# One of the gathered tiles of 128 rows in each round of the first layer is made by column copies from a transposed x in SBUF

## The edit

In layer 0, from round 5 of 49 on, the last tile of block 0 of each round is no longer gathered by GpSimd. x is loaded once and turned on TensorE in the first four rounds into `xT` (96 partitions x 12,500 nodes) in SBUF, in the space of layer 1's sums. For each of the 128 edges of the tile one column of `xT` is copied into `xgT` (96 x 128), by an instruction whose address comes from a register: 28 columns by VectorE behind each of the four blocks of a round, 16 by ScalarE. TensorE turns `xgT` back, ScalarE copies it to `gy`, and VectorE joins it. The dense part of layer 0 reads `xT` and the sums in two accumulated matmuls, in place of a load, a turn and VectorE's `input0`. The transposes of the next block's edge attributes come after the aggregation on TensorE. The memzero of layer 1's sums moves from the start of the kernel to the stage between the layers.

```diff
+    COL_FROM = 5
+    DVE_COLS = (28, 28, 28, 28)
+    ACT_COLS = P - sum(DVE_COLS)
+    XT_TILES = -(-N // P)
+    XT_GROUPS = -(-XT_TILES // HALF)
+    XT_ROUNDS = -(-XT_GROUPS // (2 * RING))
+    XT_LOAD = TILES
+    XT_LOADS = -(-XT_TILES // XT_LOAD)
+    XT_SLOTS = 5
...
+        xT = aggB
         row_tbl = spare[D:D + 1, 0:ROUNDS * P].bitcast(i32)
+        col_tbl = spare[D + 1:D + 2, 0:ROUNDS * P].bitcast(i32)
...
+        xgT = sb("xgT", [D, P])
+        xgT_bytes = xgT[:, :].bitcast(u8)
+        gy = sb("gy", [P, D])
...
+        class SingleColumns:
+
+            def __init__(self, eng, copy, name):
+                self.eng, self.copy, self.name, self.issued = eng, copy, name, 0
+            def issue(self, r, first, count, done):
+                self.issued += 1
+                at = [self.eng.alloc_register(f"{self.name}_col{self.issued}_{n}") for n in range(count)]
+                self.eng.load(at, col_tbl[0:1, ds(r * P + first, count)])
+                for k in range(count):
+                    col = self.eng.snap(at[k], True, min_val=0, max_val=(N - 1) * 4)
+                    last = self.copy(xgT_bytes[:, (first + k) * 4:(first + k + 1) * 4], xT_bytes[:, ds(col, 4)])
+                last.then_inc(done, 1)
...
+                for table, source, u in ((row_tbl, row_src, ROW_U), (col_tbl, col_src, 0)):
+                    nb = len(range(u, end, RING))
+                    sp.dma_start(table[0:1, r0 * P:(r0 + nb) * P].rearrange("o (b e) -> o b e", e=P),
+                                 source[u:end:RING, m, :]).then_inc(row_tbl_in, 16)
...
+            def load_x(k):
+                if k >= XT_SLOTS:
+                    sp.wait_ge(xs_turned, 2 * (k - XT_SLOTS + 1))
+                else:
+                    sp.wait_ge(rows_cast, 4)
+                    sp.wait_ge(row_src_cast, 4)
+                n0 = k * XT_LOAD * P
+                full = min(XT_LOAD, (N - n0) // P)
+                sp.dma_start(xs[:, k % XT_SLOTS, 0:full, :],
+                             x[n0:n0 + full * P, :].rearrange("(j p) d -> p j d", p=P)).then_inc(xs_in[k % XT_SLOTS], 16)
+                rest = min(N, n0 + XT_LOAD * P) - n0 - full * P
+                if rest:
+                    sp.dma_start(xs[0:rest, k % XT_SLOTS, full, :], x[N - rest:N, :]).then_inc(xs_in[k % XT_SLOTS], 16)
...
-                        for j in range(TILES - (u == ROW_U)):
+                        for j in range(TILES - (u == ROW_U or (u == 0 and columns))):
...
+            gather(0, x, 0, COL_FROM, False)
+            gather(0, x, COL_FROM, ROUNDS, True)
...
+                if columns is not None:
+                    pe.wait_ge(xg_dve, columns * len(DVE_COLS) + (1 - COL_FROM) * len(DVE_COLS))
+                    pe.wait_ge(xg_act, columns + (1 - COL_FROM))
+                    nc.tensor.transpose(ps_xg, xgT[:, :], ident[0:D, 0:D])
...
+            def turn_x(n):
+                k, half = n // 2, n % 2
+                tiles = range(n * HALF, min((n + 1) * HALF, XT_TILES))
+                pe.wait_ge(xs_in[k % XT_SLOTS], 16 * (k // XT_SLOTS + 1) + 16 * ((k + 1) * XT_LOAD * P > N))
+                if n >= 2:
+                    pe.wait_ge(xT_ready, n - 1)
+                for j, tile in enumerate(tiles):
+                    rows = min(P, N - tile * P)
+                    last = nc.tensor.transpose(ps_xT[half][0:D, j * P:j * P + rows],
+                                               xs[0:rows, k % XT_SLOTS, half * HALF + j, :], ident[0:rows, 0:rows])
+                last.then_inc(xs_turned, 1)
...
-                pe.wait_ge(ck_in_ready, n + 1)
+            def chunk_first_product(layer, c, n, groups=XT_GROUPS):
+
                 pe.wait_ge(ck_mid_ready, n + 1)
                 to = ps_ck[0:D, 0:CHUNK]
                 if layer == 0:
-                    nc.tensor.matmul(to, W1_s[:, :], ck_in[:, :], start=True, stop=True).then_inc(ck_mid_made, 1)
+                    pe.wait_ge(xT_ready, groups)
+                    pe.wait_ge(ck_out_ready, n + 1)
+                    nc.tensor.matmul(to, W1_s[:, :], xT[:, chunk_cols(c)], start=True, stop=False)
+                    nc.tensor.matmul(to, W1_s[:, :], aggA[:, chunk_cols(c)], start=False, stop=True).then_inc(ck_mid_made, 1)
...
-                        for n in range(1, ahead + 2):
+                        for n in range(1, ahead + 1):
                             stage_of(t, u, n)
                         aggregate(u, s, *rounds.reach(u), messages_ready)
-                        if u < 3:
+                        stage_of(t, u, ahead + 1)
+                        if layer == 0 and isinstance(t, int):
+                            for n in range(2 * (t * RING + u), min(2 * (t * RING + u + 1), XT_GROUPS)):
+                                turn_x(n)
...
-            nc.scalar.memzero(aggB[:, :]).then_inc(tables_zeroed, 1)
...
+                if columns is not None:
+                    act.wait_ge(gy_free, columns + (1 - COL_FROM))
+                    act.sem_inc(act_waited, 1)
+                    nc.scalar.copy(gy[:, :], ps_xg).then_inc(gy_in, 1)
...
+            def keep_x(n):
+                size = min(HALF * P, N - n * HALF * P)
+                act.wait_ge(xs_turned, n + 1)
+                nc.scalar.copy(xT[:, n * HALF * P:n * HALF * P + size], ps_xT[n % 2][0:D, 0:size]).then_inc(xT_ready, 1)
...
+                        if layer == 0 and u == 1 and not final and not (isinstance(t, int) and t + 1 < COL_FROM):
+                            act.wait_ge(eaT_made, t * RING + (RING + 1))
+                            act.sem_inc(act_waited, 1)
+                            single_columns.issue(t + 1, P - ACT_COLS, ACT_COLS, xg_act)
+                        if layer == 0 and isinstance(t, int):
+                            for n in range(2 * (t * RING + u), min(2 * (t * RING + u + 1), XT_GROUPS)):
+                                keep_x(n)
...
+            act.wait_ge(ck_mid_made, CHUNKS + 1)
+            act.wait_ge(xg_dve, (ROUNDS - COL_FROM) * len(DVE_COLS))
+            nc.scalar.memzero(aggB).then_inc(aggB_zeroed, 1)
...
-            def input0(c, n):
-                dve.wait_ge(ck_turned, n + 1)
-                dve.wait_ge(ck_mid_made, n + 1)
-                nc.vector.tensor_tensor(ck_in[:, :].rearrange("d (p k) -> d k p", k=KN),
-                                        ps_ck[0:D, 0:CHUNK].rearrange("d (k p) -> d k p", k=KN),
-                                        aggA[:, chunk_cols(c)].rearrange("d (p k) -> d k p", k=KN),
-                                        ALU.add).then_inc(ck_in_ready, 1)
...
+                        by_columns = layer == 0 and u == 0 and h == 1 and not (plain or (isinstance(t, int) and t < COL_FROM))
+                        by_rows = u == ROW_U and h == 1
+                        tiles = HALF - (by_rows or by_columns)
+                        full = HALF if u == 0 and h == 1 else tiles
                         dve.wait_ge(feat_made, s * 2 + (RING + h + 1))
-                        dve.wait_ge(rows_in[u][h], t * (16 * tiles) + (layer * ROUNDS + 1) * (16 * tiles))
-                        if tiles < HALF:
+                        before = layer * ROUNDS * 16 * full
+                        if u == 0 and h == 1 and (layer or by_columns):
+                            before = before - (ROUNDS - COL_FROM) * 16 if layer else COL_FROM * 16
+                        dve.wait_ge(rows_in[u][h], t * (16 * tiles) + (16 * tiles + before))
+                        if by_columns:
+                            most = tiles * D
+                            dve.wait_ge(gy_in, t + (1 - COL_FROM))
+                            nc.vector.tensor_tensor(half[:, most:], ps_feat[h][:, most:HALF * D], gy[:, :], op).then_inc(gy_free, 1)
+                            nc.vector.tensor_tensor(half[:, 0:most], ps_feat[h][:, 0:most], half[:, 0:most], op).then_inc(joined, 1)
+                        elif by_rows:
...
+                def take_columns(part, r):
+                    dve.wait_ge(eaT_made, r * RING + 1)
+                    dve.sem_inc(dve_waited, 1)
+                    columns.issue(r, sum(DVE_COLS[:part]), DVE_COLS[part], xg_dve)
...
+                        if layer == 0 and not plain:
+                            r, part = (t + 2, 0) if u == RING - 1 else (t + 1, u + 1)
+                            if not (isinstance(r, int) and not COL_FROM <= r < ROUNDS):
+                                take_columns(part, r)
...
+                    one_round(0)
+                    with dve.Fori(1, ROUNDS) as t:
+                        one_round(t)
+                else:
+                    one_round(0)
+                    with dve.Fori(1, COL_FROM - 2) as t:
+                        one_round(t, plain=True)
+                    for t in range(COL_FROM - 2, COL_FROM):
+                        one_round(t)
```

More of the change, by code:

```diff
@@ L89, in gnn_two_layers_kernel @@
     assert CHUNKS * CHUNK == N and CHUNKS == CHUNK_ROUNDS * RING + 1
+    assert CHUNK <= HALF * P
     SPLIT = 112
```

(120 more changed lines are left out.)

34 lines of the change are left out of this document (16 added, 18 removed).

## What the kernel has to compute

```python
# layer 0 (edge_attr_32)
msg = relu(x[src] + edge_attr @ We + be)
h = x + segment_sum(msg, dst)
h = relu(h @ W1 + b1) @ W2 + b2
h = relu((h - mean(h, 0)) * rsqrt(var(h, 0) + 1e-5) * gamma + beta)
x = layernorm(x + h)
# layer 1 (edge_attr_17)
w = relu(edge_attr @ V1.T + c1) @ V2.T + c2
agg = segment_sum(w * x[src], dst)
x = layernorm(x + relu(x @ Ws.T + bs + agg @ Wn.T + bn))
```

## Where the time went without the edit

| | |
|---|---|
| time, median of 3 runs | 3910.69 us (3903.28 to 3911.92) |
| the profiled execution: time, span | 3902.39 us, 3900.2 us |
| GpSimd (POOL) busy | 2902.1 us, 74% |
| TensorE (PE) busy | 2627.7 us, 67% |
| VectorE (DVE) busy | 1200.1 us, 31% |
| ScalarE (ACT) busy | 689.2 us, 18% |
| chain that ended last, by engine | POOL 63%, issue 24% |
| granted TensorE clock, mean | 0.751 of full speed |

### Profiler output for the unedited kernel

The page is one execution under the profiler, slowest core; times in us unless marked ns, Lnnn a source line. Parts: engine busy times, 40 slices in busy tenths (PEclk is TensorE's granted clock), DMA queues, the critical chain, the costliest instruction groups (busy, mean ns, idle before and its releaser), DMA issues.

```text
span 3900.2 us, 84037 instructions
## 1 busy us (share of the span) xinstructions
PE 2627.7 (67%) x15146; PEld 2208.1 (57%) x15147; DVE 1200.1 (31%) x3246; ACT 689.2 (18%) x1357; POOL 2902.1 (74%) x3129
## 2 busy tenths in 40 slices
PE   4655555555555555555568888888788887878786
PEld 3433333433333333333357777778777777777686
DVE  4332222222222222232433233223332322332232
ACT  3111111111111111111331211111111111211111
POOL 7777777777777777777567777777777777777775
PEclk8777777777777877777667777777777777777777
DMA  3222222222222222222232222222222222222221
GB/s 75 58 57 58 56 56 56 58 56 56 57 57 57 56 56 58 56 58 56 72 87 55 53 51 56 52 52 54 54 52 52 54 54 52 52 54 54 53 55 41
DMA packets 200127, 220.02 MB, mean 56 GB/s; under 512 B 85244, under 2 KB 151094, under 8 KB 200094
## 3 DMA queue, kind: packets, MB, share of 16 engines
q0 software_dynamic: 97216, 149.52, 17.9%
q1 hardware_dynamic: 91902, 68.03, 6.2%
q10 hardware_dynamic: 10976, 2.13, 0.3%
HBM read 209.77 MB, written 9.60 MB: 56 GB/s over the span
## 4 chain that ended last, share of the span: by engine, by line
POOL 63%; issue 24%; SPq 4%; PE 3%; DMA 2%; ACTq 2%; DVE 1%; POOLq 1%; ACT 0%; DVEq 0%
POOL g L573 62%; SPq L375 3%; ACTq L375 1%; DMA g<-in_x_dram,idx 1%; SPq L373 1%; PE bank L685 1%; PE bank L663 1%; DMA x_rows<-shared_f 0%; PE bank L654 0%; PE bank L674 0%; POOLq L571 0%; ACTq L373 0%; POOLq L566 0%; ACT shared L917 0%; SPq L446 0%
## 5 line engine op out<-in xcount | busy, mean ns | idle before, releaser
L573 POOL DMA_INDIRECT g<-in_x_dram,idx x1519 | 1434.6, 944 | 466.6 <-issue 461.7
L573 POOL DMA_INDIRECT g<-x_rows,idx x1519 | 1433.4, 944 | 466.5 <-issue 465.6
L1108 DVE TENSOR_TENSOR g<-bank,g 128x384 f32<-128x384 f32 x686 | 381.0, 556 | 1924.5 <-DMA g<-x_rows,idx 925.3
L685 PE MATMUL bank<-onehot,g 128*96 128x96 f32 x6272 | 813.5, 301 | 7.8 <-DVE spare L1091 4.8
L685 PEld LDWEIGHTS bank<-onehot,g 128*96 128x96 f32 x6272 | 808.8, 219 | 12.0 <-issue 8.8
L674 PE MATMUL bank<-V_s,hT 97*128 97x96 f32 x3136 | 526.6, 326 | 365.6 <-DVE g L1108 205.3
L653 PE MATMUL bank<-be_rows,pick 128*128 128x384 bf16 x392 | 173.0, 441 | 825.6 <-ACT eaT L814 549.7
L674 PEld LDWEIGHTS bank<-V_s,hT 97*128 97x128 f32 x3136 | 481.2, 235 | 412.3 <-DVE g L1108 244.1
L653 PEld LDWEIGHTS bank<-be_rows,pick 128*128 128x128 bf16 x392 | 42.1, 107 | 1010.5 <-issue 523.7
L814 ACT COPY eaT<-bank 128x256 f32<-128x256 f32 (+1 forms) x392 | 145.5, 371 | 2318.4 <-issue 1349.6
L663 PE MATMUL bank<-eaT,V_pad 68*96 68x128 f32 x3136 | 544.5, 348 | 0.5 <-ACT eaT L814 0.5
(11 more groups left out here) (99 smaller groups left out, 836.3 us busy)
## 6 DMA issues: line engine op xcount, KB each, us to landing
gx<-in_x_dram SPq DMA_DIRECT2D x3528, 0.4 KB
gx<-x_rows SPq DMA_DIRECT2D x3528, 0.4 KB
gx<-in_x_dram ACTq DMA_DIRECT2D x2744, 0.4 KB
gx<-x_rows ACTq DMA_DIRECT2D x2744, 0.4 KB
ea<-in_edge_attr_dram SPq DMA_DIRECT2D x196, 128.0 KB
g<-in_x_dram,idx POOLq DMA_INDIRECT x1519
g<-x_rows,idx POOLq DMA_INDIRECT x1519
ea<-in_edge_attr_dram SPq DMA_DIRECT2D x196, 68.0 KB
```

The costliest lines, as they stand in the source:

```text
L573: nc.gpsimd.indirect_dma_start(out=g[:, u, j * D:(j + 1) * D], out_offset=None, in_=table[:, :], in_offset=bass.IndirectOffsetOnAxis(ap=id ...
L685: last = nc.tensor.matmul(ps_agg[0:D, 0:WINDOW], g[:, u, j * D:(j + 1) * D], of[:, j, :], start=(j == 0), stop=(j == TILES - 1))
L1108: nc.vector.tensor_tensor(half, ps_feat[h][:, 0:HALF * D], half, op).then_inc(joined, 1)
```

## Measured

Run time stayed within half a per cent, down by 0.36%.

The changed kernel took 3894.03 us, median of 20 runs (3873.39 to 3918.83), against 3911.46 us (3903.28 to 3913.49, 20 runs) for the kernel before. The ratio is 0.9964, with a 95% interval of 0.9947 to 0.998: faster by 17.4 us, a third of what was forecast. The time lies inside the forecast range of 3850 to 3898 us, near its slow end. The spread between runs went from 10 to 45 us.

The account below looks back on a forecast made before the run. The prediction took GpSimd's gathers to bound layer 0, with the added work fitting in other engines' idle time. Its sum was 3910.7 - 55.1 + 5 = 3860.6, rounded to 3860 us, between 3850 and 3898 us.

Parts of the forecast that it names:

- save 55 us in layer 0: Layer 0, GpSimd: one gather fewer in each of 44 rounds, at 1.252 us each, saves 55.1 us.
- cost 5 us elsewhere: Allowance added to the time: 3 us for contention, 2 us for the memzero before layer 1 and the busier start.
- a term that the forecast put at nothing: TensorE, turns moved behind the aggregation: no time in the sum; the forecast said only that TensorE's added turns fit.
- 2 us for that and a busier start: Before layer 1 and at the start: of the 10.68 us memzero and the busier start, 2 us allowed.
- GpSimd sets the pace of layer 0: Layer 0: GpSimd's 1519 gathers, 1.252 us each, 38.8 us a round, wait for no other engine.
- 3 were for contention: Layer 0: little contention expected between gathers and small VectorE copies; 3 us allowed.
- The rival that was named: Layer 0: a copy costs VectorE 0.27 us, a round 41.7 us, VectorE limits, kernel 4040 us; chance of slower 0.11.
- the 15 to 20 us that were estimated: Layer 0, VectorE: 112 column copies a round, 8 us, with register work for each address 15 to 20 us.
- the limit of 26 us: Layer 0, VectorE's room in a round: 37.5 us less 11.5 us busy, or 0.23 us for each of 112 copies.

## Afterwards

### Why the prediction was wrong

The change was forecast to save 55 us in layer 0 and to cost 5 us elsewhere, 3860 us in all; the kernel took 3894.03 us in place of 3911.46 us, a gain of 17.4 us. The time falls inside the stated range of 3850 to 3898 us, but what took up the difference was nowhere in the sum.

**The main cause.** The missing time was lost in layer 1. The change moves TensorE's turns (transposes) of a later block's edge attributes behind the aggregation, which sums a block's messages, in the code that both layers share. In layer 1 ScalarE first copies those turned edges and then makes the relu of the hidden units of the block before, in one queue; so the relu came to stand behind the aggregation too, and TensorE's next product waits for the relu. With the turns of layer 1 alone put back, the kernel took 3850.68 us, a ratio of 0.9865 (0.985 to 0.988) to the kernel before, against 0.9964 and, in a second measurement, 0.9986 for the change as made. The difference, 0.0099 to 0.0121, is 39 to 47 us. The kernel before with only the turns moved took 3945.75 us in place of 3903.19 us. And with the turns left late but ScalarE's relu put ahead of its copy, the kernel took 3850.66 us. Taken away in two ways and added alone, the same cause moved the time by about the same amount.

**The step that failed** was a term that the forecast put at nothing, without a reason. It took the change to be one of layer 0, as its copies are, and looked at layer 1 only for the memzero ahead of it (2 us for that and a busier start). The moved turns were listed with the change and were given no term; they cost layer 1 the 39 to 47 us above. The trace of before had a warning: in layer 1 TensorE was busy for 1293.34 of 1600 us, 81%, in layer 0 for 945.41 of 1690 us, 56%.

```profile
2200.00:3800.00 1600.00, 1293.34 (x8518) 1233.20 (x8517) 488.69 (x1348) 291.43 (x559) 1209.01 (x1282) 0.75 0.24 53
```

The kernel before with only the turns moved shows that the same order is nearly free in one layer and not in the other: the gathers of layer 0 spanned 1901.3 us for 1899.2, those of layer 1 1932.4 us for 1895.8. That the smaller idle share is the reason is an inference. The layers differ in more: the relu behind ScalarE's copy is that of the messages in layer 0 and that of the hidden units in layer 1.

**What was right.** The forecast held that GpSimd sets the pace of layer 0 and that 44 gathers fewer, at 1.252 us each, are worth 55 us. With the turns of layer 1 put back the gathers of layer 0 span 1849.0 us in place of 1899.2, so 50 us. The other 5 were lost in the first 85 us of the kernel, where TensorE also turns x: GpSimd's stalls there are 6.3 us in place of 2.3, and some gathers are longer. In all that kernel gained 3903.19 - 3850.68 = 52.5 us, where 50 had been forecast. That the two agree is in part luck: of the 5 us allowed, 3 were for contention and 2 for the memzero and the start, while contention and the memzero cost nothing that can be measured and the start cost 5. What lengthens the start was not tested by itself; in the kernel before with only the turns moved, the stalls there were 4.3 us.

**The rival that was named** was that VectorE becomes the limit, once a column copy takes more than 0.23 us, and that the kernel then takes 4040 us. It did not come. With its register work a copy cost (546.6 + 444.5) / 4928 = 0.20 us, which is 112 x 0.20 = 22.5 us a round, a little over the 15 to 20 us that were estimated and not far inside the limit of 26 us. The margin was small: in 300 to 1700 us VectorE's join had waited 755.3 us for gathered rows in the kernel before and waited 28.5 us in the changed one (line, count, busy, mean | idle before, releaser):

```profile
L1108 DVE TENSOR_TENSOR g<-bank,g 128x384 f32<-128x384 f32 x253 | 140.9, 557 | 766.5 <-DMA g<-in_x_dram,idx 755.3 <-PE bank L654 10.5
```

```profile
L1241 DVE TENSOR_TENSOR g<-bank,g 128x384 f32<-128x384 f32 x224 | 118.2, 548 | 28.6 <-DMA g<-in_x_dram,idx 28.5
```

With each group of column copies made one copy of adjacent columns, and the turns of layer 1 put back, VectorE's busy time in 100 to 1800 us fell from 975.81 to 515.11 us and the kernel took 3851.98 us, beside 3850.68 us with the column copies: they cost nothing that can be measured, neither as a load nor by contention with the gathers, which took 944 ns each either way.

**The strongest other explanation** of the loss in layer 1 was the memzero of layer 1's sums, which now stands ahead of it (10.7 us of ScalarE before). With the memzero in place and the turns of layer 1 put back, GpSimd did not stall at all in layer 1, and its gathers spanned 1895.7 us for 1895.8 before the change.

**The spread of the runs** stays open in part. TensorE's granted clock goes with it, loosely. At the start of layer 1 in the changed kernel (us, then PE, PEld, DVE, ACT and POOL busy, granted clock, DMA share, GB/s):

```profile
1950.00:2000.00 50.00, 32.41 (x174) 31.04 (x173) 7.42 (x20) 5.54 (x11) 34.07 (x37) 0.57 0.20 43
2000.00:2050.00 50.00, 43.99 (x244) 41.79 (x244) 12.75 (x31) 7.66 (x15) 35.61 (x38) 0.59 0.23 51
```

and with the turns put back:

```profile
1950.00:2000.00 50.00, 30.75 (x218) 30.14 (x218) 11.00 (x28) 6.12 (x12) 37.80 (x41) 0.70 0.23 48
2000.00:2050.00 50.00, 42.44 (x283) 40.70 (x283) 11.91 (x30) 10.03 (x19) 37.80 (x41) 0.75 0.25 54
```

In the changed kernel the granted clock was 0.57 and 0.59 of full speed in these stretches, nearer to the lower level of 1.2 GHz, and 0.70 and 0.75 with the turns put back, and GpSimd lost 3.7 and 2.2 us of busy time. But the second profile of the changed kernel lost 1.9 us in the second stretch at a clock of 0.78:

```profile
1950.00:2000.00 50.00, 30.37 (x180) 29.06 (x180) 8.00 (x21) 4.58 (x9) 35.30 (x38) 0.60 0.19 45
2000.00:2050.00 50.00, 38.24 (x263) 36.10 (x263) 13.96 (x34) 8.89 (x18) 35.87 (x38) 0.78 0.20 49
```

In 2200 to 3800 us, where 12.2 of the 20.1 us of stalls lie, the clock was 0.74 in the changed kernel and 0.75 before. Over the changed kernel's 20 runs (3873.39 to 3918.83 us) the three quickest had a mean clock of 0.747 to 0.748 and the three slowest 0.735 to 0.741, but one run of 3891.93 us had 0.725. Without the loss the runs lay closer together: within 1.7 us with the turns put back, within 6.7 us with the relu ahead of the copy (four runs each). How much of the loss goes by way of the clock was not tested by itself.

### What to carry to other kernels

When a change edits code that several stages share, sum it for every stage, and look first at the stage where the engine that the edit touches has the least idle time. When work is moved down one engine's queue, follow what waits for it into the next engine's queue: everything that stands behind it there moves too, here the relu of an earlier block, which does not need those turned edges. A quick sign in a trace that the leader has changed is the releaser of the join: transfers when GpSimd leads (834 us), TensorE when it does not (213 us).

### What the runs showed of the hardware

In layer 0 of the changed kernel VectorE's copies of a single column between places in SBUF, with an address from a register, ran at one in about 0.105 us: 28 took 3.04 us from first start to last end, and the mean length of one is 0.198 us. Ahead of each such group stood some 2.4 us without recorded work, in which 28 registers are loaded:

```profile
1020.94 3.04 DVE L419 COPY xgT<-spare 96x4 uint8 x28 [2.35 <-issue]
```

They did not slow the gathers. At the start of the kernel a gather that ran beside long copies with conversion was slower:

```profile
9.55 1.88 POOL L640 DMA_INDIRECT g<-in_x_dram,idx  x1 [0.30 <-issue]
...
9.92 1.29 DVE L1079 CAST shared_f<-shared 128x1024 f32<-128x1024 int32 x2
...
11.73 0.95 POOL L640 DMA_INDIRECT g<-in_x_dram,idx  x1 [0.30 <-issue]
```

This gather took 1.88 us in place of 0.94 and ended at 11.43 us, 0.2 us behind VectorE's two casts. The kernel before has the same at its start, a gather of 1.56 us that ended at 11.09 us beside the same casts, which ended at 10.88 us, so it is not of the change:

```profile
9.53 1.56 POOL L573 DMA_INDIRECT g<-in_x_dram,idx  x1 [0.30 <-issue]
9.59 1.29 DVE L950 CAST shared_f<-shared 128x1024 f32<-128x1024 int32 x2
```

The Trainium skill, "SBUF — State Buffer", section "SBUF: two separate sides", says that GpSimd cannot write the descriptors of a DMA issued from its queue while VectorE holds their shared pair of ports in a two-port copy within SBUF. The end of the slow gather just behind the long casts agrees with it, though no run here shows that the casts used both ports; the 4928 single-column copies, at 944 ns a gather with them and without them, show that copies this small left the gathers as they were.
